# Dense layers on one Trainium2 core: the next turn's input turned by VectorE blocks and 16 transfers

**Profile.** One profiled execution on the slowest core, in us unless ns is written; L12 is line 12 of the kernel. 1 busy time (PEld: TensorE's weight loads), 2 busy tenths in 40 slices (PEclk: granted clock), 3 DMA queues, 4 the chain that ended last, 5 costly groups with the idle time before them and its releaser, 6 DMA issues.

```text
span 1316.0 us, 23219 instructions
## 1 busy us (share of the span) xinstructions
PE 1290.5 (98%) x7554; PEld 815.8 (62%) x7554; DVE 755.2 (57%) x1448; ACT 746.3 (57%) x987; POOL 187.7 (14%) x336
## 2 busy tenths in 40 slices
PE   6998999999999999999999999999999999999996
PEld 3665333333333333333788888888888888888885
DVE  6996174737374653355853836628457375473733
ACT  4678999999999999999322212223132122221311
POOL 4766030303121211222000000000000000000000
PEclk9998999999999999999999999999999999999998
DMA  5589745445454445230110100001001000010000
GB/s 188 217 267 261 217 121 133 122 120 135 115 140 134 121 111 147 83 90 9 42 37 1 49 1 16 32 0 48 0 0 48 0 32 16 0 48 0 17 1 19
DMA packets 65925, 103.14 MB, mean 78 GB/s; under 512 B 13104, under 2 KB 27312, under 8 KB 64432
## 3 DMA queue, kind: packets, MB, share of 16 engines
q1 hardware_dynamic: 65840, 102.06, 27.0%
HBM read 68.45 MB, written 33.55 MB: 78 GB/s over the span
## 4 chain that ended last, share of the span: by engine, by line
PE 94%; DVE 3%; issue 1%; ACT 1%; DMA 0%; DVEq 0%; ACTq 0%
PE psum L1569 49%; PE psum L1147 22%; PE psum L1124 16%; PE psum L625 3%; PE psum L1282 2%; PE psum L628 1%; PE psum L611 1%; PE psum L1292 0%; DVE g_stats L518 0%; DVE ra L645 0%; PE psum L603 0%; DVE ms L586 0%; DVE lo L567 0%; ACT probs L1103 0%; PE psum L930 0%
## 5 line engine op out<-in xcount | busy, mean ns | idle before, releaser
L1103 ACT ACTIVATE probs<-psum 128x1024 f32<-128x1024 f32 x544 | 499.9, 1285 | 3.7 <-PE psum L1124 3.5
L1147 PE MATMUL psum<-probs,V 128*32 128x512 f32 (+3 forms) x2560 | 305.5, 540 | 0.0
L1124 PEld LDWEIGHTS psum<-QT,KT 64*128 64x128 f32 x1280 | 108.8, 185 | 238.0 <-ACT probs L1103 193.5
L1650 ACT ACTIVATE temp<-psum,S_scales 128x512 f32<-128x512 f32 x128 | 86.6, 688 | 276.0 <-PE psum L1569 272.8
L1569 PE MATMUL psum<-ha_s,Wr 128*128 128x512 f32 x1024 | 235.2, 391 | 0.0
L1124 PE MATMUL psum<-QT,KT 64*128 64x512 f32 (+3 forms) x1280 | 231.4, 435 | 3.3 <-ACT probs L1103 1.8
L1569 PE MATMUL psum<-hb_s,Wr 128*128 128x512 f32 x1024 | 234.1, 390 | 0.0
L1569 PEld LDWEIGHTS psum<-ha_s,Wr 128*128 128x128 f32 x1024 | 192.2, 188 | 40.1
L1569 PEld LDWEIGHTS psum<-hb_s,Wr 128*128 128x128 f32 x1024 | 191.7, 188 | 39.4
L1073 POOL TENSOR_SCALAR_AFFINE_SELECT probs<-probs 128x256 f32<-128x256 f32 x256 | 106.0, 435 | 368.8 <-ACT probs L1103 360.8
L1670 DVE CAST ha_s<-temp 128x512 fp32r<-128x512 f32 x128 | 54.7, 427 | 148.1 <-ACT temp L1650 145.9
(11 more groups left out here) (98 smaller groups left out, 903.4 us busy)
## 6 DMA issues: line engine op xcount, KB each, us to landing
KT<-qk_parts SPq DMA_DIRECT2D x256, 64.0 KB, 2.5
QT<-qk_parts SPq DMA_DIRECT2D x256, 64.0 KB, 2.4
staged<-wffn SPq DMA_DIRECT2D x11, 1024.0 KB, 5.4
v_all<-vst SPq DMA_DIRECT2D x8, 1024.0 KB, 5.5
qk_parts<-hi SPq DMA_DIRECT2D x16, 512.0 KB, 5.6
qk_parts<-lo SPq DMA_DIRECT2D x16, 512.0 KB, 6.8
V<-v_all SPq DMA_DIRECT2D x32, 256.0 KB, 3.2
x_in<-x SPq DMA_DIRECT2D x9, 512.0 KB, 4.0
```

Source lines behind the costliest of these rows:

```text
L1103: nc.scalar.activation(probs[turn_of(u, i, NPB)][:, 0:n], p_s[turn_of(u, i, NSB)][:, 0:n], ACT.Exp).then_inc(probs_ready, 1)
L1124: ins = pe.matmul(p_s[turn_of(u, i, NSB)][:, n * QW + c:n * QW + c + w], KT[rows, h // 2, kb * P:(kb + 1) * P], QT[rows, h // 2, qt * QW + ...
L1147: ins = pe.matmul(p_o[order % 2][h * STRIP:(h + 1) * STRIP, q0:q0 + w], V[:, kb, h, :], probs[turn_of(u, i, NPB)][:, n * QW + c:n * QW + c ...
L1650: nc.scalar.activation(dst, bank[n % NBK][:], ACT.Gelu, scale=S[:, layer, m:m + 1]).then_inc(h23_ready, 1)
```

**Timings so far.**

- time, median of 3 (lowest to highest): 1318.47 us (1318.24 to 1320.06)
- profiled execution: time, span: 1317.71 us, 1316.0 us
- granted TensorE clock, mean: 0.993
- TensorE matmul busy: 1290.5 us, 98%
- VectorE busy: 755.2 us, 57%
- ScalarE busy: 746.3 us, 57%
- chain of waits that ended last: TensorE 94%, VectorE 3%
- share of that chain in the FFN matmuls (L1569): 49%

**Computes.**

```
x = x + layernorm(attention(layernorm(x)) @ Wo)          # x: 2 x 2048 x 256
x = x + layernorm(ffn(layernorm(x)))

def ffn(x):                                              # 256 -> 1024 -> 1024 -> 1024 -> 256
    h = silu((x @ w1.T) * s1) * ((x @ w2.T) * s2)
    h = gelu((h @ h1.T) * sh1)
    h = gelu((h @ h2.T) * sh2)
    return (h @ w3.T) * s3
```

**Patch.** The turns 0 to 6 of the `exact` branch no longer call `turn_xf`. VectorE transposes `xf` in 32x32 blocks into the buffer of `y`, and 16 transfers issued by SyncE put the blocks at their places in `xfT`. VectorE waits for all of them where it waited for the PSUM banks, and makes `xs` from `xfT`. The input of turn 0, made during attention, is still turned by TensorE.

```diff
+def place_blocks(sp, blocks, xT, landed):
+    n = P // STRIP
+    src = blocks.rearrange("p (c j f e) -> p (c j) f e", c=DC, f=n, e=STRIP)
+    dst = xT.rearrange("p c (j a e) -> p (c j) a e", a=n, e=STRIP)
+    for a in range(n):
+        for f in range(n):
+            sp.dma_start(dst[f * STRIP:(f + 1) * STRIP, :, a],
+                         src[a * STRIP:(a + 1) * STRIP, :, f]).then_inc(landed, 16)
...
                         load_x(sp, g, x, (it + 2) % NG, x_in)
+                        wait_apart(sp, passed, blocks_ready, it + 1)
+                        place_blocks(sp, y[:].rearrange("p j d -> p (j d)"), xfT[:], xt_in)
...
                         for layer, (W, src_s, src) in enumerate(((H1, ha_s, ha), (H2, hb_s, hb))):
-                            if layer == 1 and not last:
-                                wait_apart(pe, passed, step_m, at(it, MIX_STEPS, MIX_STEPS))
-                                turn_xf(pe, g, p_mix, xt_ready)
...
                             ln_apply(nc, g, step, 1, lambda j: x2[:, slot, j], lambda j: g.xf[:, j])
+                            step.join()
                             assert step.n == MIX_STEPS
+                            blocks = y[:].rearrange("p j d -> p (j d)").rearrange("p (c j e) -> p j c e", c=DC, j=TG)
+                            nc.vector.transpose(blocks, g.xf[:].rearrange("p j (c e) -> p j c e", c=DC)
+                                                ).then_inc(blocks_ready, 1)
...
                             if layer == 2 and not last:
-                                for b in range(2):
-                                    dve.wait_ge(xt_ready, at(it, 2, b + 1))
-                                    if exact:
-                                        split_xf(nc, dve, g, b, p_mix[b][:], xs_ready, at(it, 2 * DC, 2 * DC + 2 * b))
...
+                                dve.wait_ge(xt_in, at(it, NBLOCK, NBLOCK))
+                                if exact:
+                                    for c in range(DC):
+                                        hi, lo, done = xs[:, 0, c], xs[:, 1, c], at(it, 2 * DC, 2 * DC + 2 * c)
+                                        nc.vector.tensor_copy(hi, xfT[:, c]).then_inc(xs_ready, 1)
+                                        dve.wait_ge(xs_ready, done + 1)
+                                        nc.vector.tensor_tensor(lo, xfT[:, c], hi.bitcast(F32),
+                                                                ALU.subtract).then_inc(xs_ready, 1)
```

More of the change, by code:

```diff
@@ L1447, in ffn @@
         y_made = sem("y_made_f")
-        xt_ready = sem("xt_f")
+        blocks_ready = sem("blocks_ready")
+        xt_in = sem("xt_in")
+        NBLOCK = (P // STRIP) ** 2 * 16
         ob_ready = sem("ob_ready")
@@ L1522, in program @@
                     sp.wait_ge(out_done, (NG + 2) * 16)
+                    sp.wait_ge(xt_in, (NG - 1) * NBLOCK)
                     sp.wait_ge(at_in, NG * 16)
@@ L1757, in body @@
                             if layer == 2 and not last:
-                                for b in range(2):
-                                    dve.wait_ge(xt_ready, at(it, 2, b + 1))
-                                    if exact:
-                                        split_xf(nc, dve, g, b, p_mix[b][:], xs_ready, at(it, 2 * DC, 2 * DC + 2 * b))
-                                    else:
-                                        nc.vector.tensor_copy(by_token(xfT[:], b),
-                                                              bank_tokens(p_mix[b][:])).then_inc(xs_ready, 2)
+                                dve.wait_ge(xt_in, at(it, NBLOCK, NBLOCK))
[6 more added lines that the diff above has]
+                                                                ALU.subtract).then_inc(xs_ready, 1)
+                                else:
+                                    dve.nop().then_inc(xs_ready, 2 * DC)
                         def put_y(j):
```

**Effect.** Change in run time: -0.45%.

| | before | changed |
|---|---|---|
| time, median of 6 (lowest to highest) | 1320.20 us (1318.24 to 1321.20) | 1313.20 us (1312.48 to 1315.29) |
| ratio, 95% interval | | 0.9955 (0.9945 to 0.9965) |
| profiled execution, span | 1316.0 us | 1310.5 us |

Three of the six runs of before are those of the first table; with all six its median is 1320.20 us. The ratio times 1318.47 us gives 1312.5 us, so the gain is about 5.9 us (4.6 to 7.3 us by the interval). The ratio is not the quotient of the two medians in the table: that is 0.9947, or 7.0 us.

A forecast was written before the change was run, and what follows sets the result against it. TensorE's gapless matmul stream was taken to bound the dense turns; removing transposes from seven turns gave 1318.5 - 5.5 = 1313 us, with added VectorE and DMA work hidden. Predicted 1313.0 us, range 1310.8 to 1316.5.

The forecast's parts named there:

- The removal is worth 7 x 0.79 = 5.5 us: TensorE's stream between H1 and H2: the eight transposes cost 0.79 us in each of seven turns, all on the critical path.
- VectorE's added work: Between xf and the splits of H1: block transpose of 1.2 to 2.5 us, hidden by VectorE's later idling and TensorE's PSUM banks.
- The splits of xs: On VectorE, reading their input from SBUF: expected to save VectorE a little, no size given.
- 86 ns a packet: DMA queue: 256 packets per engine take 22 us, landing near 775 us; VectorE wants them at 764.5, stands about 10 us.
- as late as about 781 without cost: VectorE before the splits of xs: transfers may land 30 us after their start, since W3 needs the H2 outputs only after 792.
- the way to a slower kernel: Packets at 172 ns land near 797; TensorE stands 15 us before W3 in seven turns, about 1418 us; slower given 0.09.

**Why the prediction held, and where its terms were off.**

**The main cause.** The change makes the kernel about 6 us faster (ratio 0.9955, 0.9945 to 0.9965) because eight TensorE transposes left TensorE's gapless stream in each of seven turns, 0.90 us a turn. (A turn takes 512 tokens through the dense layers; the transposes stood between its layers H1 and H2, and W3 comes after H2.) With the transposes put back where nobody reads them, and all else of the change in place, the kernel took 1318.83 us, ratio 1.0001 (0.9991 to 1.001) to the kernel before, and the step from turn to turn went back from 84.07 to 84.97 us.

**"The removal is worth 7 x 0.79 = 5.5 us": right mechanism, the term too small.** The 0.79 us came from two neighbouring starts in the timeline of the kernel before, that of the transposes (762.32 us) and that of H2 (763.11 us). The step from turn to turn shrank by 0.90 us, 6.3 us in all. The missing 0.11 us a turn stood in the next group: H2 took 29.11 us from its start to W3's behind the transposes and 29.01 us without them. With 16 transposes in a row instead of eight, the second eight added 0.88 us by the starts and 0.87 us to the step, so a transpose costs about 0.11 us and the first pair of starts understates eight of them by about 0.1 us. Why the starts are recorded so wasn't isolated. The chain of waits of the kernel before already had the eight at 0.87 us, 6.1 us in seven turns (start us, us, what):

```profile
762.48 0.87 PE psum L1292 x8
```

**VectorE's added work was expected to stay hidden: right.** That work is the block transpose and the wait for the transfers; VectorE also splits every output into its high and its low part, and it makes `xs`, the next turn's input, in the same way. The block transpose was forecast at 1.2 to 2.5 us and took 1.25 us, no more than an elementwise operation of the same 1024 elements (1.23 us). With the block transpose, the transfers and their wait left out, the kernel took 1313.54 us (ratio 0.9961, 0.9947 to 0.9975), with the same step of 84.07 us. The splits of xs did get shorter, as expected, but brought nothing: they were still in place when the transposes were put back and the gain was gone.

**The transfers were priced at 86 ns a packet, to land near 775 us and keep VectorE standing about 10 us: wrong.** It didn't stand at all; its first read of the transferred data came at 763.99 us, straight after its own last split, and the last packets lie near 763.1 us. The 86 ns was a mean over packets of 1550 bytes on average (102.06 MB in 65840), nearly all to or from HBM (68.45 MB read and 33.55 MB written there). The 128-byte packets from SBUF to SBUF took 12 ns each. The pace was SyncE's instead: 16 issues in 10.45 us, each landing about 2 us after it (median), while the packets kept the DMA engines busy for only 22.4% of the time (750 to 765 us). This error did no harm because the wait it forecast would have been without cost, as the next point shows. The Trainium skill, "DMA: Bandwidth & Descriptors", section "Why small descriptors are slow (HBM only)", says that transfers from SBUF to SBUF don't suffer the penalty that small descriptors have at HBM. The low price per packet fits that, but no run here has packets this small at HBM to compare with, and per byte they still took more than the queue's mean, about 0.10 ns (53.8 us of engine time for 0.524 MB) against 0.056 ns (86 ns for 1550 bytes).

**The transfers may land "as late as about 781 without cost": borne out from both sides.** That is 48 us after H1's start (733.06 us). With the transfers made twice VectorE waited 11.57 us, until 776.70 us, 43.0 us after H1's start, and the kernel took 1313.90 us (ratio 0.9957, 0.9943 to 0.9971): no cost. VectorE splits an output in 1.1 us where TensorE brings one every 3.7 us, and W3 asks for them only after H2. With the transfers made three times VectorE waited 22 to 25 us a turn, W3's matmuls came one by one behind the splits, and the kernel took 1354.07 us in one run, 5.7 us more a turn. In its first two turns VectorE got its data 53.7 and 56.6 us after H1's start, and the turns took 5.3 and 8.2 us more; what lies beyond 48 us is 5.7 and 8.6 us. Part of that cost is a lower granted clock (0.50 for about 7 us in the second turn, some 1.7 us), so the agreement is not exact. The limit lies between 43.0 and 53.7 us; where exactly wasn't measured. So the way to a slower kernel was real, but not at this number of transfers. (Its price for packets at 172 ns, 15 us a turn, is a little low by its own count: 797 - 781 = 16 us.)

**The time.** 1313.0 us was forecast from 1318.47 us less 5.5; 1313.20 us was measured. The agreement within 0.2 us is partly luck: the removal was worth 0.8 us more than its term, and the baseline of three runs was low, as the median of all six runs of the kernel before is 1320.20 us. The two errors work against each other.

**What to carry to other kernels.**

In a stream of one engine without gaps, price what you remove by the step from one turn to the next, or by the starts of the groups on both sides of it, and not by the instruction's own duration: a transpose was recorded with 272 ns and was worth 112 ns (0.90 us for eight). Work moved off that engine was free here because it ended before the latest moment from which VectorE could still work off its backlog in time. Look for that moment by asking how fast the engine works off a backlog, not where it first waits. Here many small transfers from SBUF to SBUF were paced by their issues on the queue that sends them (0.65 us each), and the mean of a queue that mostly moves large packets said nothing about small ones.

**What the runs showed of the hardware that was not expected.**

- The transfers' 28672 pieces appear as 30464 more packets over the whole run, 1792 too many, which is 16 for each of the 112 transfers. The Trainium skill, "DMA: Bandwidth & Descriptors", section "Why a DMA increments its semaphore by 16 and not by 1", says that each engine that takes part ends its share with a write to the semaphore; the trace agrees with it, at 16 packets a transfer.
- VectorE's block transpose of 128x1024 float32 elements ran at the speed of an elementwise operation: 1.25 us, against 1.23 us.
- VectorE's rounding copy, the first half of a split, was faster from SBUF than from PSUM, 420 against 682 ns for 128x512; the subtraction, its second half, took the same from both, 693 and 691 ns.
- A few idle bits were enough to lower TensorE's clock. With the transfers made three times, it idled about 0.7 us before each of three single matmuls, and the granted clock then fell from 1.00 (2.4 GHz) to 0.50 (1.2 GHz) for about 7 us in the second turn (801.3 to 808 us). The recorded time of a single 128x256 matmul rose with it from 0.38 to 0.58 us.
